# State-space phase reordered, gated attention unrolled and reordered, expert weights split in a decoder kernel

### What is the reference?

```python
# state-space layer: 256 inner channels, 16 states
x, z = split(u @ W_in.T + b_in)
dbc = x @ W_x.T + b_x                        # 8 for delta, 16 for B, 16 for C
delta = softplus(dbc[..., :8] @ W_dt.T + b_dt)
h = h * exp(delta * A) + x * (delta * B)     # scan over time
y = (sum_n h * C + x * D) * silu(z);  out = y @ W_out.T + b_out

# gated linear attention, 16 heads of 8
Q, K, V = X @ q1.T, X @ k1.T, X
G = sigmoid(V_head . gw);  Gc = exp(clip(cumsum(log G))) + 1e-6
R = silu(K_head . sw)
O1 = Q . (cumsum(K V R / Gc) * Gc)
E = V[1:] - O1[:-1];  K2 = sigmoid(X @ k2.T * c);  Qm = -leaky(-Q / sqrt(8))
O2 = Qm . cumsum(K2 E);  out = (O1 + O2) @ c_proj.T

# experts: 8, each token goes to the one whose centroid scores highest
ys = x + relu(layernorm(x) @ W1[e].T + b1[e]) @ W2[e].T + b2[e]
out = alpha * ys + (1 - alpha) * x
```

### What was edited?

In the state-space phase B is projected together with C and the delta row, then transposed on PE (4 small transposes in the place of 16 matmuls with 128 x 16 outputs for a group); the bias of the delta projection becomes a ninth row of its weights, so that its results stay in PSUM, read there by Abs on ScalarE and by VectorE's max-and-add. That delta step moves from unit 4 to unit 3, the residual sum to unit 5, its statistics to unit 6, GpSimd's inverse deviation from unit 5 to unit 6 (behind the product `dx` of unit 5), the normalised output to unit 7. The two skip matmuls go to units of different distance. In `gla` the loop over groups is written out, the two gate projections become one (K's fold into X's: `wkT` times `sw` once), queries are gated before the reciprocals, the shifted queries are made at the end of the group, and the two accumulator banks alternate by sequence instead of by stage. In the experts each tile has one number, from which its expert and its place in the table follow by a shift; second weights of all experts are kept in `XC`, loaded during the narrow attention; the per-tile load has 646 columns instead of 1158, in 8 slots instead of 6; the counting matmuls are bfloat16; and PE reads the tile's number from SBUF into a register before its second matmuls.

State-space phase:

```diff
                     pe.matmul(pj[0][0:RX, :], w_x[:, RX:2 * RX], xi[:, slot, 1, :], start=False, stop=True)\
                         .then_inc(proj_mm, 1)
+                if p == 2:
+                    pe.wait_ge(proj_read, at + 4)
+                    pe.sem_inc(mark, 1)
                     for c in range(4):
-                        for j in range(2):
-                            mm = pe.matmul(pj[1][:, c * N:(c + 1) * N], xi[:, slot, j, c * P:(c + 1) * P],
-                                           w_xB[:, j * N:(j + 1) * N], start=(j == 0), stop=(j == 1))
+                        mm = pe.transpose(pj[1][:, c * N:(c + 1) * N], dbc[INPUT, c * P:(c + 1) * P], ident[INPUT, INPUT])
                     mm.then_inc(proj_mm, 1)
-                if p == 2:
-                    pe.wait_ge(proj_read, at + 3)
                     for j in range(2):
                         if j == 1:
-                            pe.wait_ge(Bt_ready, g + 1)
-                        pe.matmul(pj[j][:, :], w_dt[32:32 + 8, j * P:(j + 1) * P], dbc[32:32 + 8, :]).then_inc(proj_mm, 1)
+                            pe.wait_ge(proj_read, at + 5)
+                        pe.matmul(pj[j][:, :], w_dt[STEP, j * P:(j + 1) * P], dbc[STEP, :]).then_inc(proj_mm, 1)
                 if p == 5:
+                    pe.wait_ge(dt_ready, (g + 1) * DT)
                     for j in range(2):
-                        pe.wait_ge(proj_read, at + 4 + j)
-                        if j == 0 and needed(g - 1):
+                        if j == 1 and needed(g - 1):
                             pe.wait_ge(r_ready, g - 1)
-                        pe.matmul(pj[j][:, :], w_in[:, (2 + j) * P:(3 + j) * P], xT[:, slot, :]).then_inc(proj_mm, 1)
+                        pe.matmul(pj[1 - j][:, :], w_in[:, (2 + j) * P:(3 + j) * P], xT[:, slot, :]).then_inc(proj_mm, 1)
                 if p == 6:
                     pe.wait_ge(dx_ready, g + 1)
+                    pe.wait_ge(proj_read, at + 7)
                     for j in range(2):
-                        pe.wait_ge(proj_read, at + 6 + j)
                         for c in range(4):
                             mm = pe.transpose(pj[j][:, c * P:(c + 1) * P], dx[:, j, c * P:(c + 1) * P], ident)
                         mm.then_inc(proj_mm, 1)
...
                     if now := lagged(g, p, 2):
                         u, at, gy = now
...
-                                pe.wait_ge(y_step, (gy - 1) * YS + half + 1)
+                        if nq == 0 and needed(gy * YS):
+                            pe.wait_ge(y_step, (gy - 1) * YS + half + 1)
+                        if (half, nq) in SKIP:
                             pe.matmul(chunked(yp[half][:, :]), skip[:, half, :],
-                                      by_chunk(xi[:, slot if p >= 2 else 1 - slot, half, :]), start=True, stop=False)
+                                      by_chunk(xi[:, slot if p >= 2 else 1 - slot, half, :]), start=(nq == 0), stop=False)
                         pe.wait_ge(hC_dve, u + 1)
                         pe.wait_ge(hC_pool, u + 1)
                         for k in range(4):
                             mm = pe.matmul(yp[half][:, :].rearrange("p (b t) -> p b t", b=GROUP), ident,
-                                           of_state(states(32, at), k), start=False, stop=(nq == 3 and k == 3))
+                                           of_state(states(32, at), k), start=(k == 0 and nq == 0 and (half, 0) not in SKIP),
+                                           stop=(nq == 3 and k == 3))
                         mm.then_inc(y_mm, 1)
...
-                    act.activation(chunked(dbc[0:RX, :]), by_chunk(pj[0][0:RX, :]), ACT.Identity, bias=b_x[0:RX, :])\
+                    act.activation(chunked(dbc[0:41, :]), by_chunk(pj[0][0:41, :]), ACT.Identity, bias=b_x[0:41, :])\
                         .then_inc(proj_read, 1)
+                    act.activation(dbc[INPUT, :], pj[0][INPUT, :], ACT.Identity, bias=b_x[INPUT, :]).then_inc(proj_read, 1)
                 if p == 2:
+                    act.wait_ge(proj_mm, at + 4)
+                    if needed(g * GROUP):
+                        act.wait_ge(diag_ready, g * GROUP)
+                    act.activation(Bt[:, :], pj[1][:, 0:GROUP * N], ACT.Identity).then_inc(proj_read, 1)
                     for j in range(2):
                         act.wait_ge(proj_mm, at + 5 + j)
                         if needed(g * DT):
                             act.wait_ge(dt_ready, g * DT)
-                        act.activation(dtr[:, j, :], pj[j][:, :], ACT.Identity, bias=b_dt[:, j:j + 1]).then_inc(proj_read, 1)
+                        act.activation(spl[:, j, :], pj[j][:, :], ACT.Abs).then_inc(dt_ready, 1)
                 if p == 3:
-                    act.wait_ge(proj_read, g * N_ACT + 5)
-                    act.activation(spl[:, :, :], dtr[:, :, :], ACT.Abs).then_inc(dt_ready, 1)
-                    act.wait_ge(dt_ready, g * DT + 1)
+                    act.wait_ge(dt_ready, g * DT + 2)
                     act.activation(spl[:, :, :], spl[:, :, :], ACT.Exp, scale=-1.0).then_inc(dt_ready, 1)
-                    act.wait_ge(dt_ready, g * DT + 2)
+                    act.wait_ge(dt_ready, g * DT + 3)
                     act.activation(spl[:, :, :], spl[:, :, :], ACT.Ln, bias=1.0).then_inc(dt_ready, 1)
                 if p == 5:
                     for j in range(2):
                         act.wait_ge(proj_mm, at + 7 + j)
                         if needed((g - 1) * YS):
                             act.wait_ge(y_step, (g - 1) * YS)
-                        act.activation(zs[:, slot, j, :], pj[j][:, :], ACT.Silu, bias=b_in[:, 2 + j:3 + j]).then_inc(proj_read, 1)
+                        act.activation(zs[:, slot, j, :], pj[1 - j][:, :], ACT.Silu, bias=b_in[:, 2 + j:3 + j]).then_inc(proj_read, 1)
...
-                    if p == 6 and there(g - 1):
+                    if p == 7 and there(g - 1):
...
-                if p == 1:
-                    dve.wait_ge(proj_mm, g * PJ + 4)
-                    if needed(g * GROUP):
-                        dve.wait_ge(diag_ready, g * GROUP)
-                    dve.tensor_tensor(Bt[:, :], pj[1][:, 0:GROUP * N], b_xB, ALU.add).then_inc(Bt_ready, 1)
-                if p == 4:
-                    dve.wait_ge(dt_ready, g * DT + 3)
+                if p == 3:
+                    dve.wait_ge(dt_ready, g * DT + 4)
                     if needed((g - 1) * U - 1):
                         dve.wait_ge(dA_ready, (g - 1) * U)
                     dve.scalar_tensor_tensor(delta[:, slot].rearrange("p a t -> p (a t)"),
-                                             dtr[:, :, :].rearrange("p a t -> p (a t)"), 0.0,
+                                             pair[:, :, :].rearrange("p a t -> p (a t)"), 0.0,
                                              spl[:, :, :].rearrange("p a t -> p (a t)"), ALU.max, ALU.add)\
                         .then_inc(dt_ready, 1)
 
...
-                    if p == 4 and there(g - 1):
+                    if p == 5 and there(g - 1):
                         dve.wait_ge(out_mm, g)
                         dve.wait_ge(xr_ready, g)
                         if needed(g - 1):
                             dve.wait_ge(x_out, g - 1)
                         dve.tensor_tensor(r[:, :, :], by_batch(pj[0][:, :]), xr[:, :, :], ALU.add).then_inc(r_ready, 1)
+                    if p == 6 and there(g - 1):
                         dve.wait_ge(r_ready, g)
                         row_stats(dve, lambda b: r[:, b, :], stats[:, :, :], mv[:, :, :], vec, (g - 1) * VEC, mark)
                     if there(g) and more(g):
...
-                    if p == 3 and there(g - 1):
+                    if p == 2 and there(g - 1):
                         pool.tensor_tensor(xr[:, :, :], X[:, bass.ds((g - 1) * GROUP, GROUP), :], bcast(bor, 1, GROUP),
                                            ALU.add).then_inc(xr_ready, 1)
-                    if p == 5 and there(g - 1):
+                    if p == 6 and there(g - 1):
...
```

Gated linear attention:

```diff
+            for g in range(NG + 1):
+                step(g, g % 2, g + 1 < NG)
...
+            pe.matmul(pj[1][:, 0:H], wkT, sw).then_inc(fold_mm, 1)
...
                     pe.wait_ge(by_act, g * N_ACT + 2)
                     for b in range(GROUP):
-                        pe.matmul(pj[1][:, b * H:(b + 1) * H], xT[:, b * T:(b + 1) * T], gw)
-                        mm = pe.matmul(pj[1][:, BH + b * H:BH + (b + 1) * H], kT[:, b * T:(b + 1) * T], sw)
+                        mm = pe.matmul(pj[1][:, b * 2 * H:(b + 1) * 2 * H], xT[:, b * T:(b + 1) * T], gs[:, :])
                     mm.then_inc(proj_mm, 1)
+                if half == (1, 1):
                     pe.matmul(pj[0][:, :], wk2, xT[:, :]).then_inc(proj_mm, 1)
                 if half == (2, 0):
-                    pe.wait_ge(by_dve, g * N_DVE + 3)
+                    pe.wait_ge(by_dve, g * N_DVE + 5)
+                    pe.matmul(pj[1][:, 2 * BH:3 * BH], tri, ga[:, 0, :]).then_inc(proj_mm, 1)
```

(138 more changed lines are left out.)

225 lines of the change are left out of this document (106 added, 119 removed).

### Where does the old version spend its time?

One profiled execution on the slowest core, in us unless ns is written; L12 is line 12 of the kernel. 1 busy time (PEld: TensorE's weight loads), 2 busy tenths in 40 slices (PEclk: granted clock), 3 DMA queues, 4 the chain that ended last, 5 costly groups with the idle time before them and its releaser, 6 DMA issues. The chain is left out here.

```text
span 3948.4 us, 104352 instructions
## 1 busy us (share of the span) xinstructions
PE 3427.2 (87%) x41696; PEld 2229.7 (56%) x41696; DVE 2429.8 (62%) x5652; ACT 2011.3 (51%) x3938; POOL 2015.6 (51%) x1790
## 2 busy tenths in 40 slices
PE   7898988988599999796999989868888879998576
PEld 3444444444355555564666657645555557777576
DVE  6877877878355555485555548656666645553365
ACT  5555555554366666442666644335555446663254
POOL 5667667677378777563111116436666601113465
PEclk8999999999799999897999999979999979997598
DMA  3121212121830000000000000000000000000386
GB/s 124 68 80 70 78 72 78 72 75 65 267 96 2 2 2 2 16 1 17 6 5 5 4 11 1 5 6 2 2 2 2 2 12 6 6 5 22 102 260 191
DMA packets 48994, 182.12 MB, mean 46 GB/s; under 512 B 11678, under 2 KB 23073, under 8 KB 39360
## 3 DMA queue, kind: packets, MB, share of 16 engines
q1 hardware_dynamic: 44224, 167.68, 12.8%
q0 software_dynamic: 4352, 8.47, 0.6%
HBM read 167.13 MB, written 43.65 MB: 53 GB/s over the span
## 5 line engine op out<-in xcount | busy, mean ns | idle before, releaser
L494 DVE TENSOR_TENSOR_SCAN XC<-ssm_dA,ssm_db 128x2048 f32<-128x2048 f32 x128 | 565.6, 4419 | 146.3 <-PE ssm_db L349 124.3
L556 POOL TENSOR_TENSOR XC<-XC,XB 128x1536 f32<-128x1536 f32 x128 | 492.6, 3849 | 296.2 <-DVE XC L494 172.8
L363 PE MATMUL ssm_y<-XC,ssm_wt 128*128 128x512 f32 x1024 | 495.3, 629 | 1.6 <-POOL XC L556 1.6
L438 ACT ACTIVATE ssm_dA<-ssm_delta,ssm_nega 128x508 f32<-128x508 f32 x512 | 325.0, 707 | 107.5 <-DVE XC L494 107.5
L1163 POOL TENSOR_TENSOR self_pm<-self_pT,self_wt 128x512 f32<-128x512 f32 x256 | 322.4, 1295 | 56.1 <-ACT self_pT L905 56.1
L363 PEld LDWEIGHTS ssm_y<-XC,ssm_wt 128*128 128x128 f32 x1024 | 197.3, 201 | 230.3 <-issue 220.9
L1169 POOL TENSOR_TENSOR XC<-XC,XB 128x128 f32<-128x128 f32 x128 | 58.9, 460 | 399.8 <-DVE XB L1063 399.8
L2365 POOL TENSOR_TENSOR XC<-XC,gla_wt 128x512 f32<-128x512 f32 x128 | 160.8, 1276 | 165.7 <-ACT XC L2216 165.7
L349 PE MATMUL ssm_db<-XB,ssm_dxT 32*128 32x128 f32 x4096 | 174.8, 299 | 70.3 <-DVE XC L494 68.6
L349 PEld LDWEIGHTS ssm_db<-XB,ssm_dxT 32*128 32x128 f32 x4096 | 145.7, 198 | 136.1 <-DVE XC L494 113.2
L1049 DVE TENSOR_REDUCE self_nmax<-self_scores 128x4 f32<-128x512 f32 x256 | 158.5, 682 | 89.5 <-PE self_scores L789 89.5
(11 more groups left out here) (432 smaller groups left out, 8601.6 us busy)
## 6 DMA issues: line engine op xcount, KB each, us to landing
XB<-c_rows SPq DMA_DIRECT2D x64, 1024.0 KB, 4.6
experts_we<-in_w_experts SPq DMA_DIRECT2D x72, 579.0 KB
sorted<-in_padding SPq DMA_DIRECT2D x1, 33280.0 KB
experts_rt<-sorted SPq DMA_DIRECT2D x72, 65.0 KB
ssm_xT<-in_xT SPq DMA_DIRECT2D x16, 256.0 KB, 4.6
self_wt<-in_w_self SPq DMA_DIRECT2D x1, 1412.0 KB, 6.0
mlp_wt<-in_w_mlp SPq DMA_DIRECT2D x1, 1347.0 KB, 5.8
cross_ctx_t<-in_ctx SPq DMA_DIRECT2D x16, 77.0 KB
```

What stands on the lines that cost most here:

```text
L363: mm = pe.matmul(yp[half][:, :].rearrange("p (b t) -> p b t", b=GROUP), ident, of_state(states(32, at), k), start=False, stop=(nq == 3 and ...
L438: o = act.activation(dA[:, p % 2, :].rearrange("p (b k t) -> p b k t", b=GROUP, k=4)[:, :, k, 1:T], by_batch(delta[:, slot, half, :])[:, : ...
L494: dve.tensor_tensor_scan(states(0, p).rearrange("p m t -> p (m t)"), dA[:, p % 2, :], db[:, :], 0.0, ALU.mult, ALU.add).then_inc(h_ready, 1)
L556: pool.tensor_tensor(states(32, p).rearrange("p (b k) t -> p b k t", k=4)[:, :, 0:3, :], states(0, p).rearrange("p (b k) t -> p b k t", k= ...
```

### What were the times without the change?

| what | value |
|---|---|
| median time | 3929.3 us |
| the profiled execution's own time | 3950.17 us |
| its span | 3948.4 us |
| PE busy, share of the span | 3427.2 us, 87% |
| DVE / ACT / POOL busy | 2429.8 / 2011.3 / 2015.6 us |
| granted TensorE clock, mean | 0.927 |
| `gla`, 2600 to 3180 us | PE 490.95, DVE 363.31, POOL 359.40, ACT 294.75 us busy; clock 0.92 |
| experts, 3620 to 3948 us | PE 219.51, DVE 158.63, POOL 177.42, ACT 124.41 us busy; clock 0.76; DMA 0.55 busy, 171 GB/s |

### What did the forecast say?

No one engine bounds the three phases all the time; in-order engines wait at badly placed jobs. Savings of 80 + 70 + 25 = 175 us, less 20 for new waits, gave 3929 - 155 = 3774 us, 8 in 10 between 3700 and 3850.

### Did it help?

New time over old: 0.953, so faster.

| | median us | ratio to before, 95% interval |
|---|---|---|
| before | 3929.05 (3926.95 to 3929.87) | |
| after | 3743.41 (3743.09 to 3746.58) | 0.953 [0.9518, 0.9542] |

A forecast was written before the change was run, and what follows sets the result against it.

The forecast's parts named there:

- State space, 80 us foretold: State-space phase: transposes' wait, delta step with residual, and B's small matmuls together save some 5 us for each of 16 groups.
- The failed step: State space, VectorE between two scans: delta step from PSUM under half of 3.42 us, residual and statistics moved; about 2 us back.
- The wait of PE at the transposes of GpSimd's product: State space: the scan at 326.05 waited 6.35 us for PE; inverse deviation moved behind the product gives about 2.5 us back.
- B's 16 matmuls: State space: the small matmuls cost PE 1.96 us where PE is the limit; transposes need perhaps 0.3 us.
- The feared wait for ScalarE: State space: a wait of PE for ScalarE comes with B's transposes, at unit 2; no separate size or chance given.
- The floor: State space: PE's own work keeps a group above about 55 us.
- Gated attention, 70 us foretold: Gated attention: earlier gating and the folded gate projection save some 4.5 us for each of 16 groups.
- PE's wait for the gated queries at the seam: Gated attention: PE stood 3.30 us at each seam, and scores behind took 1.84 us for 1.14; earlier gating removes that.
- Experts, 25 us foretold: Expert phase: 20 us from smaller weight loads with more slots, and about 5 more from the bfloat16 counts.
- ScalarE's 79 us for weights: Expert phase: ScalarE waited 79.0 us for weights in 72 tiles; loads shrink to 56% of their columns, 20 us counted.
- The feared register reads on PE: Expert phase: reads stop PE at each tile, 1.5 us x 72; part of the slower case near 3960 us, slower 0.05.
- The 20 us held back: Whole kernel: 20 us subtracted from the 175 us summed savings, for new waits.

### Why was the prediction right, and where its steps were off?

The prediction was 3774 us in 3700 to 3850, faster with 0.93; measured were 3743.41. Direction and range hold. Of its three terms, for three phases, only the one for the gated attention came near; the state-space phase gave 49 us more than foretold and the two others together 28 us less, so part of the closeness is that the misses cancel.

**Main cause.** The state-space phase gave 128.7 us when it alone was new, of 185.6 us in all. A group of that phase is eight units with one scan of VectorE each (scans 0 to 7), and it became 8.65 us shorter, 60.68 us to 52.03 in the mean of 14 groups. In it VectorE's chain of scans was held up once by VectorE's own closing jobs for the group before (residual sum and statistics), once by PE, which waited for GpSimd, and once by the delta step (the elementwise max-and-add that makes delta), which waited for GpSimd's instruction. With the closing jobs alone, GpSimd's inverse deviation among them, put back into their old units the kernel took 3807.85 us, 64.4 us more than after; with the delta step alone read from SBUF again 3803.55 us, 60.1 us more; with the 16 small matmuls that project B alone put back 3753.57 us, 10.2 us more. That these make 134.7 us together, close to the 128.7, is partly chance: the delta step was put back at its new place, where it never stood before, and the move of the skip matmuls was not undone.

**State space, 80 us foretold: direction right, mis-sized.** The failed step was "the delta step took 3.42 us ...; out of PSUM I expect under half, and the residual and its statistics go to units with room: about 2 us back" a group. Most of the 3.42 us was not work. In the profile before, a multiply of GpSimd had begun 1.09 us ahead of the step:

```profile
304.42 3.43 POOL L556 TENSOR_TENSOR XC<-XC,XB 128x1536 f32<-128x1536 f32 x1
```

This multiply ran to 307.85 us and the delta step from 305.51 to 308.93, 1.08 us past GpSimd's end; from PSUM all 16 take 1.22 us. The two moves together gave about 4.3 us a group: 4.9 us came off between scans 4 and 5, and 0.6 came on between scans 3 and 4, where the delta step now stands. With the closing jobs alone put back the interval 4 to 5 took 8.05 us for 5.94, so 2.1 us are the residual's and its statistics', all that I had given to both, and the other 2.2 are the delta step's. I priced the row's duration as if VectorE needed it. Fed from SBUF at its new place the step made a group 4.1 us longer (56.10 us for 52.03), because there it comes 0.67 us behind the start of a multiply of 3.96 us, where before it came 1.09 us behind the start of one of 3.43 us, and so takes 4.38 us. So the new place is only good with the PSUM operand; the PSUM operand at the old place was not run.

The Trainium skill, SBUF — State Buffer, section "SBUF: two separate sides", says that VectorE and GpSimd share a port pair as an exclusive lock, which a VectorE operation with two SBUF inputs needs against a GpSimd operation that reads SBUF, and that the loser waits for the whole instruction. The traces agree: from SBUF the step ended 1.07 to 1.09 us behind the end of GpSimd's multiply in every group but the first, and from PSUM it took 1.22 us beside the same multiply.

The wait of PE at the transposes of GpSimd's product was foretold with 2.5 us a group. PE's waits for GpSimd's product there went from 42.4 us in the phase to 2.6, which is 2.5 us a group, but PE now waits 20.9 us elsewhere, for the residual sum. The time from scan 5 to scan 7 went from 16.2 us in the mean to 14.7, so 1.5 us are left of the 2.5. B's 16 matmuls took 1.96 us a group on PE and the transposes take 0.4; put back, they made a group 1.7 us longer, the foretold difference. The feared wait for ScalarE did not show: the interval that has the transposes is as long with them as without (6.45 and 6.44 us). A step that the prediction left out is the move of the skip matmuls: the interval from scan 2 to scan 3, where one of them (1.12 us) had stood, shrank by 0.85 us, and putting B's matmuls back didn't bring it back. No run moved them alone.

The floor failed too: "PE's own work keeps a group above about 55 us", and 14 of the 16 groups take 52.0. Before, PE was busy 54.0 us a group at a granted clock of 0.95; after, it is busy 49.5 us at 1.00. Of the difference 1.7 us are B's matmuls; the other 2.8 us went with the higher clock. A floor taken from PE's busy time before (873.51 us in 16 groups are 54.6) holds only for the clock that PE had while it was being held up.

**Gated attention, 70 us foretold, 61.2 measured alone: near.** A group went from 34.2 us in the mean to 30.2, 4.0 us for the foretold 4.5. PE's wait for the gated queries at the seam is gone (46.0 us in 16 waits, 2.9 a group, where the foretold 3.30 were one of the longer ones), and the scores behind it take 1.14 us where they took up to 2.09. The folded gate projection takes 0.9 us where the two took 1.8, the foretold 0.9 less. What the prediction didn't have is that PE then waits 36.3 us, in 30 short waits, for ScalarE's copies of the scores. The gain came near the forecast all the same, as PE's busy time fell by 38 us, of which the folded projection is about 15, at a granted clock of 0.96 for 0.92. How much is due to each change of the phase stays open.

**Experts, 25 us foretold, 6.1 measured alone: the step that failed is that ScalarE's 79 us for weights are partly on the path.** They were 63 short waits that ScalarE could afford. With loads of 323 KB for 579 it waits for PE instead, and the span from first to last tile only went from 184.9 to 182.3 us. PE's stop every four tiles for VectorE's normalised rows stayed at 37 us. The feared register reads on PE cost nothing visible: inside a run of tiles its two sets of matmuls follow each other every 0.9 us, as they did without the reads.

**The 20 us held back** for new waits: the three phases alone sum to 128.7 + 61.2 + 6.1 = 196.0 us, the whole change gave 185.6, so 10 us would be lost between them. Each of these four differences is uncertain by 4 to 9 us, so this loss is not clear of noise. Self attention, unchanged, took 640.8 us where only the gated attention was new and 647.9 after, and again 648.1 with the new state space alone; but 640.9 with B's old matmuls. What makes that difference of 7 us stays open.

### What carries over to other kernels?

When an elementwise step of VectorE takes three times what the same step takes elsewhere (3.42 us for 1.22 here), look at what GpSimd runs beside it and compare the ends before its duration is taken as work; moving one operand to PSUM may be all it needs. On engines with in-order lists, move each job to the unit whose wait it can hide in, and look at where its inputs' bank is needed next. Before a price or a floor is taken from one group, look at several, and at the clock that they ran at. A long total of waits by an engine off the path is no gain in store: ask what it would wait for next.

### What did the runs show of the hardware?

- VectorE's step with two SBUF operands ran only when GpSimd's multiply was over (end 1.09 us behind it, 4.38 us in all, 1.22 us alone), and GpSimd's pair behind it grew from 2.08 to 3.07 us. With one operand in PSUM it ran beside GpSimd's multiply in 1.22 us.
- A stop of PE costs beyond its length: behind 3.50 us of waiting, 32 matmuls took 1.92 us for 1.17, at a granted clock of 0.56. Over the whole state-space phase the granted clock went from 0.95 to 0.98 and in the gated attention from 0.92 to 0.96, with nearly the same matmuls.
